# A clear of scratch columns behind each GpSimd scatter of a mixture-of-experts block

## What was changed

Behind each indirect DMA GpSimd clears columns of a scratch tensor that nobody reads: 256 columns of float32 on all 128 partitions, or 16 behind the second scatter of an expert tile. Nothing waits for a clear, except that before every eighth clear, which reuses the first of 8 slots, GpSimd waits for its own clear just before. The pairs' waits (`pace`) and their semaphore increments are gone.

```diff
+SPACERS, SPACER_W, SHORT_W = 8, 256, 16
...
+        spacer = sb("spacer", [P, SPACERS, SPACER_W])
...
-            def pace(m, pair):
-
-                if pair == 1:
-                    pool.wait_ge(attn_turned[1], m + 1)
-                elif pair == 2:
-                    pool.wait_ge(out_ready[0], m + 1)
...
-            def scatter(m, s, paced):
+            def space(at, count, width=SPACER_W):
+
+                slot = at % SPACERS
+                if slot == 0:
+                    pool.wait_ge(spaced, 1)
+                    pool.sem_clear(spaced)
+                clear = nc.gpsimd.memset(spacer[:, slot, 0:width], 0.0)
+                if slot == SPACERS - 1 or at == count - 1:
+                    clear.then_inc(spaced, 1)
+
+            def scatter(m, s):
 
                 pool.wait_ge(place_ready, m)
                 pool.sem_inc(place_taken, 1)
                 for c in range(HALVES):
                     for j in range(TPC):
-                        if paced and c + j:
-                            pace(m, c * TPC + j)
-                            pool.sem_inc(place_taken, 1)
                         for k in range(TOPK):
                             at = (c * TPC + j) * TOPK + k
                             nc.gpsimd.indirect_dma_start(
                                 queue_dram, bass.IndirectOffsetOnAxis(ap=place_i[s][:, at:at + 1], axis=0),
                                 hffn[s][c][:, j, :], None).then_inc(queued[s][c], 16)
+                            space(at, BT * TOPK)
...
                         for h in range(XPARTS):
                             nc.gpsimd.indirect_dma_start(
                                 result_dram, bass.IndirectOffsetOnAxis(ap=result_row[i % SLOTS][:, h:h + 1], axis=0),
                                 ytile[i % SLOTS][:, h, :], None, bounds_check=NO_RESULT - 1, oob_is_err=False).then_inc(y_stored[i % SLOTS], 16)
+                            space(i * XPARTS + h, STEP * XPARTS, SPACER_W if h + 1 < XPARTS else SHORT_W)
...
+            nc.gpsimd.memset(spacer[:, SPACERS - 1, :], 0.0).then_inc(spaced, 1)
             with pool.Fori(0, 2) as n:
-                scatter(n * 2 + 1, 1, True)
-                scatter(n * 2 + 2, 0, True)
-            scatter(5, 1, True)
-            scatter(6, 0, False)
...
+                scatter(n * 2 + 1, 1)
+                scatter(n * 2 + 2, 0)
+            scatter(5, 1)
+            scatter(6, 0)
```

More of the change, by code:

```diff
@@ L292, in program @@
             sem("seen_ready"), sem("count_ready"), sem("tail_ready"), sem("tails_queued"))
+        spaced = sem("spaced")
         table_ready, gate_in, gate_exp = sem("table_ready"), sem("gate_in"), sem("gate_exp")
@@ L546, in _ @@
                 pool.dma_start(result_dram[bass.ds(NO_RESULT + P + i, 1), :], tail_rows[0:1, 0:D]).then_inc(y_stored[i], 16)
+            nc.gpsimd.memset(spacer[:, SPACERS - 1, :], 0.0).then_inc(spaced, 1)
             with pool.Fori(0, 2) as n:
-                scatter(n * 2 + 1, 1, True)
-                scatter(n * 2 + 2, 0, True)
-            scatter(5, 1, True)
-            scatter(6, 0, False)
-            scatter(7, 1, False)
-            scatter(8, 0, False)
+                scatter(n * 2 + 1, 1)
+                scatter(n * 2 + 2, 0)
+            scatter(5, 1)
+            scatter(6, 0)
+            scatter(7, 1)
+            scatter(8, 0)
             experts(FIRST)
@@ L577, in _ @@
                 sums(n * 2 + 4, 0)
-                scatter(n * 2 + (1 + BATCH), 1, False)
+                scatter(n * 2 + (1 + BATCH), 1)
                 sums(n * 2 + 5, 1)
-                scatter(n * 2 + (2 + BATCH), 0, False)
+                scatter(n * 2 + (2 + BATCH), 0)
             sums(BATCH, 0)
             for b in range(BATCH - 3, BATCH + 1):
-                scatter(b + BATCH, b % 2, False)
+                scatter(b + BATCH, b % 2)
             experts(SECOND)
```

## The computation

```python
def _L0_ffn_ref(x, Wr, br, Wl1, bl1, Wl2, bl2, biases_N):
    scores_BSN = jnp.einsum('bsd,nd->bsn', x, Wr) + br
    w_BSN = jax.nn.softmax(scores_BSN, axis=-1)
    _, idx_BSK = jax.lax.top_k(scores_BSN + biases_N[None, None, :], K)      # K = 2 of N = 8 experts
    val_BSK = jnp.take_along_axis(w_BSN, idx_BSK, axis=-1)
    val_BSK = val_BSK / jnp.sum(val_BSK, axis=-1, keepdims=True)
    ...
    h_NM2H = jnp.einsum('md,ndh->nmh', x_MD, Wl1) + bl1[:, None, :]
    a_NMH, b_NMH = (h_NM2H[..., :H], h_NM2H[..., H:])                        # H = 256
    y_NMD = jnp.einsum('nmh,nhd->nmd', jax.nn.silu(a_NMH) * b_NMH, Wl2) + bl2[:, None, :]
    ...
    y_MD = jnp.einsum('mn,nmd->md', ew_MN, y_NMD)

x = x + _L0_attn_a_ref(_layernorm(x), ...)
x = x + _L0_ffn_ref(_layernorm(x), ...)
x = x + _L0_attn_b_ref(_layernorm(x), ...)
x = x + _L0_ffn_ref(_layernorm(x), ...)
```

## Where the time went without the edit

| | |
|---|---|
| median of 3 runs | 1145.88 us (1143.8 to 1146.15) |
| the profiled execution: time, span | 1145.6 us, 1143.8 us |
| TensorE busy | 815.7 us (71%) |
| VectorE busy | 720.1 us (63%) |
| GpSimd busy | 620.6 us (54%), 594 instructions |
| routing scatters L518 | 256, 288.2 us, mean 1126 ns; idle before them 238.6 us |
| result scatters L529 | 288, 283.4 us, mean 984 ns; idle before them 158.4 us |

### One profiled run, no edit

How to read it: one execution, slowest core, us unless ns; L and a number is a source line. 1 busy time by engine, 2 the same in 40 slices (tenths; PEclk the granted TensorE clock), 3 DMA queues, 4 the chain that set the end, 5 groups by cost and what they waited for, 6 DMA issues and landing times.

```text
span 1143.8 us, 19266 instructions
## 1 busy us (share of the span) xinstructions
PE 815.7 (71%) x4498; PEld 657.8 (58%) x4499; DVE 720.1 (63%) x2592; ACT 597.7 (52%) x1662; POOL 620.6 (54%) x594
## 2 busy tenths in 40 slices
PE   4687787786229999999056776765740999999930
PEld 2466666665218999999022443332430899999920
DVE  4598888875615555555167888889853455455547
ACT  2776666762213333333378888889730433343335
POOL 2005554554545666667412368777676366766640
PEclk9788877875659999999577887777865999999975
DMA  6012212322345556553212222331174555565539
GB/s 188 19 56 86 85 56 69 88 75 66 94 123 177 183 183 183 183 187 123 92 56 74 83 83 66 99 101 45 57 220 123 158 181 186 184 190 183 163 116 332
DMA packets 160929, 143.42 MB, mean 125 GB/s; under 512 B 17731, under 2 KB 133580, under 8 KB 160752
## 3 DMA queue, kind: packets, MB, share of 16 engines
q1 hardware_dynamic: 122288, 71.25, 22.3%
q10 hardware_dynamic: 20736, 37.76, 9.7%
q0 software_dynamic: 17856, 33.88, 9.1%
HBM read 94.27 MB, written 50.63 MB: 127 GB/s over the span
## 4 chain that ended last, share of the span: by engine, by line
PE 50%; DVE 19%; ACT 10%; issue 8%; POOL 7%; DMA 5%; SPq 0%; POOLq 0%; DVEq 0%; ACTq 0%
PE banks L1009 20%; PE banks L1029 10%; POOL queue_dram L518 6%; PE banks L892 4%; DVE stats L1182 3%; PE banks L1017 3%; PE banks L906 3%; PE banks L918 2%; ACT hmix L614 2%; PE banks L1064 2%; PE banks L1065 2%; PE banks L946 2%; DMA out<-xmid 1%; DVE den L1394 1%; PE banks L925 1%
## 5 line engine op out<-in xcount | busy, mean ns | idle before, releaser
L518 POOL DMA_INDIRECT queue_dram<-hffn,place_i x256 | 288.2, 1126 | 238.6 <-DVE place_i L1260 143.6
L529 POOL DMA_INDIRECT result_dram<-ytile,result_row x288 | 283.4, 984 | 158.4 <-issue 102.5
L1009 PE MATMUL banks<-xt,tile_up 128*128 128x256 f32 x1152 | 276.1, 383 | 1.6 <-DVE gated L1321 1.6
L1321 DVE SCALAR_TENSOR_TENSOR gated<-banks,tile_bias,gated 128x256 f32<-128x256 f32 x288 | 126.1, 479 | 201.5 <-ACT gated L707 200.0
L707 ACT ACTIVATE gated<-banks,tile_bias 128x256 f32<-128x256 f32 x288 | 120.9, 471 | 241.8 <-PE banks L1009 218.9
L1009 PEld LDWEIGHTS banks<-xt,tile_up 128*128 128x128 f32 x1152 | 210.5, 193 | 25.1 <-DVE gated L1321 2.0
L1029 PE MATMUL banks<-wdown_sb,gated 128*128 x1152 | 152.0, 275 | 1.3 <-DVE ytile L1329 1.3
L1029 PEld LDWEIGHTS banks<-wdown_sb,gated 128*128 128x128 f32 x1152 | 140.1, 192 | 1.9 <-issue 1.6
L892 PE MATMUL banks<-k_sb,hmix 128*128 128x128 f32 x128 | 29.4, 375 | 108.3 <-ACT hmix L614 79.1
L1017 PE MATMUL banks<-k_sb,xtile 128*128 128x128 f32 x288 | 56.4, 278 | 60.7 <-DMA xtile<-queue_dram 60.7
L892 PEld LDWEIGHTS banks<-k_sb,hmix 128*128 128x128 f32 x128 | 19.3, 188 | 120.3 <-ACT hmix L614 96.1
(11 more groups left out here) (203 smaller groups left out, 1571.5 us busy)
## 6 DMA issues: line engine op xcount, KB each, us to landing
tile_up<-w_up ACTq DMA_DIRECT2D x144, 256.0 KB, 2.9
xtile<-queue_dram SPq DMA_DIRECT2D x144, 130.0 KB, 2.2
qkv<-result_dram SPq DMA_DIRECT2D x24, 512.0 KB, 4.9
x_dram<-xres SPq DMA_DIRECT2D x32, 256.0 KB, 2.7
result_dram<-ytile,result_row POOLq DMA_INDIRECT x288
xin<-x SPq DMA_DIRECT2D x16, 256.0 KB, 5.0
xold<-x SPq DMA_DIRECT2D x16, 256.0 KB, 4.4
queue_dram<-hffn,place_i POOLq DMA_INDIRECT x256, 2.4
```

The source lines that it names most:

```text
L518: nc.gpsimd.indirect_dma_start(queue_dram, bass.IndirectOffsetOnAxis(ap=place_i[s][:, at:at + 1], axis=0), hffn[s][c][:, j, :], None).then ...
L529: nc.gpsimd.indirect_dma_start(result_dram, bass.IndirectOffsetOnAxis(ap=result_row[i % SLOTS][:, h:h + 1], axis=0), ytile[i % SLOTS][:, h ...
L1009: last = nc.tensor.matmul(ps_up[i % 2][:, h, :], tile_up[i % WSLOTS][:, h * P:(h + 1) * P], xt[i % 2][:], start=True, stop=True)
L1321: last = nc.vector.scalar_tensor_tensor(gated[i % GSLOTS][:, h, :], ps_up[i % 2][:, HCH + h, :], tile_bias[i % STEP][:, HCH + h:HCH + h + ...
```

## On the chip

The kernel now needs 1.4% more time.

The changed kernel takes 1163.25 us (median of 10 runs, 1159.91 to 1169.22), beside 1146.27 us for the kernel before in the same comparisons: ratio 1.0145, 95% interval 1.0121 to 1.0169, some 17 us slower. The profiled execution has a span of 1163.1 us.

What follows compares the result with a forecast made beforehand. It took TensorE to bound the expert stages and GpSimd's scatters the stretches between routing and experts. Exposed scatters, expert tiles and dropped waits summed to +8 to +35 us, likeliest +14: 1160 us, range 1130 to 1184.

Steps and rivals of the forecast that it cites:

- What a clear costs a scatter: On GpSimd behind each scatter: a 256-column clear takes 0.3 us, half to all of it added to the scatter's 1.26 us.
- The prediction's rival: Between scatters: the 0.30 us gap is preparation that runs beneath a clear, so clears cost nothing; 1132 us, chance of faster 0.33.
- The exposed scatters: Between routing and each expert stage: 54 scatters on the path each lose 0.15 to 0.3 us, costing 8 to 16 us.
- The expert stages: Per expert tile: scatters and clears against TensorE's 2.84 us cost nothing to 0.13 us, 0 to 19 us over 144 tiles.
- The dropped waits: In five batches of the first stage only, where GpSimd waits for places anyway: dropping them returns about nothing.

## Afterwards

### Why the prediction was right

**The main cause.** Clears are work in the instruction order of GpSimd, and in the last three batches of the mixing stage, whose 48 scatters the second expert stage waits for, nothing else sets the pace: in all eight traces TensorE turns its first tile 5.2 to 5.5 us behind the start of the last scatter. With clears of 256 columns behind that stage's 128 scatters alone, and everything else as before, the kernel took 1155.97 us beside 1145.83 us (ratio 1.0082, interval 1.0051 to 1.0112), and the stage grew from 230.8 to 242.2 us, as in the full change (242.6 us). Of the loss, the larger part follows the length of the clears: with 512 columns in the mixing stage alone the kernel took 1186.77 us, with all 544 clears of the change at 16 columns 1148.93 us. The latter is still some 5 us above the 1143.9 us without pair waits and clears, and most of that is not explained.

**The direction and the sum** held: 1160 us were forecast, 1163.25 us measured, and the largest term, the scatters that stand alone on the path, had the mechanism that the runs show. That the figure came so close is in part luck: the sum left out some 2 us that the earlier batches of the mixing stage cost and some 2 us that the dropped waits gave back, and it reached the cost of the expert stages by another path than the one that cost it.

**What a clear costs a scatter.** The prediction estimated 0.3 us for 256 columns from a clear of one column and an addition over 512, and half to all of it as cost. The trace shows 0.33 us for the clear, and the gap ahead of the next scatter shrinks from 0.30 to 0.16 us: net 0.20 us. The prediction's rival was that this gap is preparation which runs beneath a clear, so that a clear costs nothing and a scatter comes 0.25 us sooner. It was half right in size: 0.14 us go, but the clear's own time is paid.

**The exposed scatters**, those between routing and an expert stage that are themselves the path, were put at 54 and 8 to 16 us. In the kernel before, GpSimd's last wait for places ends at 816.60 us and the last scatter starts at 881.0 us, 64.4 us; after, these are 824.56 and 898.4 us, 73.8 us. That is 9.4 us, as much as 47 steps of 0.20 us; a pause of 1.72 us and scatters that took 0.9 us less in all are in it too. The batches before add 2.4 us, though their 80 clears would come to 16 us at 0.20 us each. There GpSimd waited for VectorE's places once per batch: with clears in the mixing stage alone the stage's waits for places shrank by 8.5 us in all and its scatters' own time by 4.8 us, most of both in these batches. Clears in the attention stage alone made a ratio of 1.0019 (1.0002 to 1.0036), some 2 us, in line with the 16 x 0.20 = 3 us of its last batch. So about 64 scatters were exposed, not 54.

**The expert stages** were given 0 to 19 us, on the reasoning that a tile's scatters might outgrow TensorE's 2.84 us. They came to 2.77 us, and TensorE did not slow: 200.3 us from the first to the last turned tile, 200.4 us before. The cost came by a path that the prediction did not name. In the second expert stage GpSimd pauses for about 2 us some 25 us before the last tile is turned, in both kernels; before the change it caught up within 20 us, with the clears it no longer did. So it had 13 scatters left once the last tile was turned, not 12, and did them every 1.38 us, not 1.34 us: the time from the last turned tile to the last result scatter grew from 15.0 to 17.2 us in the second expert stage and from 15.0 to 17.0 us in the first. With the clears in the expert stages alone the ratio was 1.0047 (1.0029 to 1.0064), about 5 us for both.

**The dropped waits** were given nothing. Alone they made the kernel 0.2% faster, ratio 0.9980 (0.9964 to 0.9996), about 2 us. Which of them did it was not looked for. The four parts, each alone (mixing, experts, attention, waits), add up to 0.82 + 0.47 + 0.19 - 0.20 = 1.28%, some 15 of the 17 us and within the interval of the whole change, 1.21 to 1.69%.

### What to carry to other kernels

An instruction that nobody waits for is still paid for by whatever comes behind it on its engine. Ask of each stretch whether that engine waits for others there: where it does, the waits swallow part of the filler, up to their length, and where it doesn't, all of it shows but what the gap around it gives back (0.14 of 0.33 us here). An engine with a tenth of slack in a loop can be filled up without slowing the loop, but it then no longer makes up for its pauses, and the bill comes at the loop's end as backlog.

### What the runs showed of the hardware

A clear on GpSimd took 0.139 us for 16 columns, 0.329 us for 256 and 0.542 us for 512 (means): 0.79 to 0.83 ns for each further column, and an offset near 0.12 us. The Trainium skill, "Trainium Kernel Development and Optimization", section "NeuronCore Architecture", gives GpSimd a clock of 1.2 GHz, 0.83 ns a cycle. The clears agree with one column a cycle.

The idle time ahead of an indirect DMA depends on what ran before it: 0.30 us behind another indirect DMA, 0.16 to 0.18 us behind a clear of any of the three widths. The clear itself follows an indirect DMA at once (0.2 us of idle time ahead of 544 clears in all). No run here shows what is done in that time.

Some scatters take up to 4.6 times their 0.96 us in the kernel before (4.45 us), and the other kernels have such scatters too. Timelines of VectorE and of GpSimd in the kernel before, 816 to 824 us:

```profile
817.05 2.35 DVE L1460 TENSOR_TENSOR_SCAN num<-expo,num,rotated 128x1024 f32<-128x1024 f32 x1
819.32 2.33 DVE L1461 TENSOR_TENSOR_SCAN den<-expo,den 128x1024 f32<-128x1024 f32 x1
...
822.12 1.21 DVE L1466 TENSOR_TENSOR rope_s<-expo,banks 128x1024 f32<-128x1024 f32 x1
...
817.87 2.30 POOL L518 DMA_INDIRECT queue_dram<-hffn,place_i  x1 [0.30 <-issue]
820.48 1.94 POOL L518 DMA_INDIRECT queue_dram<-hffn,place_i  x1 [0.31 <-issue]
822.72 0.96 POOL L518 DMA_INDIRECT queue_dram<-hffn,place_i  x1 [0.30 <-issue]
```

Both long scatters end 0.77 us behind the end of a VectorE scan that reads two operands from SBUF. So it is throughout the mixing stage of this trace: all 26 scatters of over 1.1 us end 0.76 to 0.84 us behind the end of a VectorE instruction with two operands in SBUF. The scatter at 822.72 us runs beside one that takes its second operand from `banks` in PSUM, and lasts 0.96 us. Not every scatter that overlaps a two-operand instruction is long: one that starts at 754.05 us, 0.06 us behind the start of such a scan, takes 0.96 us too. The Trainium skill, "SBUF — State Buffer", section "Who interferes with whom", says that a VectorE instruction with two SBUF inputs contends with a GpSimd instruction that reads SBUF, and that whichever was issued first holds the shared ports while the other blocks. These rows agree with that if a scatter counts as such a reader; the section itself infers that making descriptors needs the write interface, which such a VectorE instruction leaves free, and the rows speak against that. No run isolates it. Spacing the scatters did not rid the kernel of it: the 256 routing scatters take 290.3 us with the clears and 288.2 us without.
